# A mixture-of-experts kernel: three batches of the result summed during the last blocks, and a block list ordered for it

## The chip, the cores and the metric

The kernel runs on one core of a Trainium2 chip. The metric is the device time of one execution in microseconds (us); lower is better. Engines: TensorE (PE, with PEld for its weight loads), VectorE (DVE), ScalarE (ACT), GpSimd (POOL) and SyncE (SP), which here only issues DMAs.

## What is computed

x is [4, 512, 128] float32: four batches of 512 tokens.

```python
x = L0_attn_x
sa, ca, ga, sb, cb, gb = ...                    # from silu(c) @ wmod; |ga|, |gb| >= 0.25
h = _layernorm(x) * (1 + ca) + sa
x = x + ga * attention(h)                       # 16 heads of 8, then @ Wo + bo
h = _layernorm(x) * (1 + cb) + sb
x = x + gb * ffn(h)
# ffn: logits = h @ router_w.T over 8 experts, the top 2 with softmax weights;
#      expert(h) = gelu(h @ w1.T + b1) @ w2.T + b2, 512 hidden; weighted sum of the two
```

## The kernel before, in words

Attention runs in 16 groups `G` (4 batches by 4 groups of 4 heads), each of 8 steps. The router of a batch runs among the groups of the next one; the last batch's router runs among the first expert blocks (`last_batch`, L1024, on VectorE). Each token of each batch is entered twice, by expert, into a table in DRAM, `slots_scr`, with eight indirect DMAs a batch from GpSimd (`enter`, L581); each expert has a region of rows of its own there, filled in the order of the batches.

The expert stage takes the table in blocks of 128 rows, `BLOCKS` = 39, enough for any choice of experts. It runs all blocks in one loop on every engine. For block `i`:

- SyncE loads the rows into `xb` (`load_rows`, L365, the DMA at L381), six buffers, so the load of block i waits for the result of block i-6 (`yb_r`).
- TensorE transposes it (`turn_block`, L1260), multiplies with `w1` (`expand`, L1275, matmuls at L1282), ScalarE applies GELU (L745), TensorE multiplies with `w2` (`contract`, L1286, matmuls at L1292). The order on TensorE is expand(i), transpose(i+1), contract(i-1).
- VectorE copies the row numbers out of the block (`keep_x`, L988, its first copy at L991), copies the transposed block (L996), picks the expert's `w1` (`pick_w1`, L999, copy at L1005) two blocks ahead, and adds `b2` to the result (`add_b2`, L1016, at L1020).
- ScalarE weighs the result into `yb`, six buffers (L753), and GpSimd scatters its rows by token to `y_scr` in DRAM (`scatter_y`, L592, DMA at L595), one semaphore `y_w` for each buffer.

Which expert a block belongs to and where it starts is worked out on VectorE in two lists. `PART[0]`, the first `FULL` = 17 blocks, is listed during group 14 from the counts after three batches (`list_blocks(0, ...)`) and holds only full blocks. `PART[1]`, the other 22, is listed in three steps in iterations 9, 10 and 11 (`LIST_AT`): `count_blocks` (rows of each expert, then blocks, then their running sum `cum`), `pass_experts` (`over` = "block number >= cum", 22 blocks by 8 experts; its sum over the experts is the block's expert) and `first_slots` (the start row from `over` and `skip`). Its loads wait on SyncE for all entries of the last batch (`ent_w`, L368), for `start_r`, and for the padding rows (`pad_w`). The engines read the expert numbers in registers eight at a time (`LOADS`), at L1010 on VectorE.

After the loop SyncE waits for the scatters of all 39 blocks (L428), loads `y_scr` in four DMAs of 512 KB, one a batch, into `y_room` (the old `probs`, L430), and the sum `x + gb * (y0 + y1)` runs as three operations of 128x512 a batch: batches 0, 2, 3 on VectorE (L1071, then L225 and L226 in `gated_sum`), batch 1 on GpSimd (L642, L225, L226). A store of 256 KB follows for each (L435), in the order 0, 2, 1, 3. SyncE, like every engine, works through its own queue in order; `link` makes an operation wait for the one before on the same engine.

## Time and profile before

| | us |
|---|---|
| median of 3 runs | 356.11 |
| lowest, highest | 355.9, 360.1 |
| the profiled execution, time | 355.33 |
| the profiled execution, span | 353.5 |
| TensorE busy (share of the span) | 287.7 (81%) |
| VectorE busy | 247.9 (70%) |
| ScalarE busy | 230.0 (65%) |
| GpSimd busy | 173.3 (49%) |
| mean granted clock of TensorE | 0.933 |

The time is the device's for the whole execution; the span runs from the first to the last instruction of the profiled one. The granted clock is a share of the full 2.4 GHz; 0.50 is the lower level, 1.2 GHz. In the rows below `out<-in` names tiles, xN counts merged instructions, and `[0.48 <-DVE xbT L996]` is idle time ahead of an instruction and what ended it.

### The profile page before, as it was taken

The numbers are of one execution on the slowest core, as the hardware profiler recorded it, in microseconds if no ns is written. First come the engines' busy times: TensorE is split into PE (matmuls) and PEld (weight loads), VectorE is DVE, ScalarE is ACT, GpSimd is POOL, SyncE is SP. The second block draws the span as 40 slices with busy tenths as digits, with TensorE's granted clock in tenths as the row PEclk, the third lists the DMA queues.
The fourth block names the chain that finished last, engine by engine and source line by source line (L and its number), as shares of the span: only waits on it lengthen the run. The fifth ranks groups of instructions, "written<-read, shape, count | busy, mean of one in ns | idle before, by whom it ended". The sixth has DMA issues, their size and how long they took to land.

```text
span 353.5 us, 7649 instructions
## 1 busy us (share of the span) xinstructions
PE 287.7 (81%) x2507; PEld 153.9 (44%) x2507; DVE 247.9 (70%) x553; ACT 230.0 (65%) x522; POOL 173.3 (49%) x268
## 2 busy tenths in 40 slices
PE   2828779996999996999999999988978699899600
PEld 1614222221232321232322323337968689899500
DVE  5664988996899995889899896416758335445226
ACT  1433258996787875878789878966676638677500
POOL 6127650778706377606355064711627765454512
PEclk9988988999899996999999999999999969999955
DMA  6245023111421221443244211620214222121085
GB/s 194 76 137 151 3 91 98 49 49 46 135 80 59 76 66 45 137 145 113 77 134 138 63 61 32 219 69 9 62 32 114 78 76 64 53 67 52 18 210 146
DMA packets 34278, 31.15 MB, mean 88 GB/s; under 512 B 5167, under 2 KB 27827, under 8 KB 34240
## 3 DMA queue, kind: packets, MB, share of 16 engines
q1 hardware_dynamic: 31968, 26.43, 25.9%
q0 software_dynamic: 2272, 4.24, 3.4%
q8 instruction: 21, 0.34, 0.4%
q14 instruction: 17, 0.14, 0.1%
HBM read 17.50 MB, written 12.62 MB: 85 GB/s over the span
## 4 chain that ended last, share of the span: by engine, by line
PE 52%; DVE 19%; POOL 7%; issue 7%; ACT 7%; DMA 4%; DVEq 1%; SPq 1%; POOLq 0%; ACTq 0%
PE pv L1164 13%; PE ring L1148 7%; PE mxp L1282 7%; DVE mcol L852 7%; PE mxp L1292 7%; PE mxp L1137 5%; ACT probs L720 4%; PE ring L1105 3%; PE ring L1178 2%; DMA probs<-y_scr 2%; POOL slots_scr L588 1%; POOL w_all L511 1%; ACT o_sb L682 1%; PE ring L1193 1%; DVEq L1010 1%
## 5 line engine op out<-in xcount | busy, mean ns | idle before, releaser
L852 DVE TENSOR_REDUCE mcol<-mxp 128x2 f32<-128x1024 f32 x128 | 149.1, 1220 | 18.1 <-PE mxp L1137 17.2
L720 ACT ACTIVATE probs<-ring 128x512 f32<-128x512 f32 x256 | 139.0, 595 | 28.8 <-PE ring L1148 26.6
L1164 PE MATMUL pv<-probs,vcur 128*32 128x256 f32 x1024 | 83.6, 400 | 1.8 <-ACT o_sb L682 1.8
L1148 PE MATMUL ring<-qs,ks 51*128 51x512 bf16 x256 | 79.9, 392 | 2.1 <-DVE attn L861 0.9
L1137 PE MATMUL mxp<-ks,qs 48*128 48x512 bf16 x256 | 72.9, 394 | 8.3 <-DVE mcol L852 8.0
L595 POOL DMA_INDIRECT y_scr<-yb,dest x39 | 39.2, 1005 | 36.2 <-ACT yb L753 24.1
L745 ACT ACTIVATE g_sb<-mxp,w_blk 128x128 f32<-128x128 f32 x156 | 44.4, 368 | 6.9 <-PE mxp L1282 5.6
L1282 PE MATMUL mxp<-xbT,w_blk 128*128 128x128 f32 x312 | 43.2, 283 | 5.3 <-DVE xbT L996 3.1
L1292 PE MATMUL mxp<-w_all,g_sb 128*128 x312 | 43.2, 284 | 2.3 <-ACT g_sb L745 2.3
L1164 PEld LDWEIGHTS pv<-probs,vcur 128*32 128x32 f32 x1024 | 20.8, 109 | 53.6 <-issue 42.3
L1282 PEld LDWEIGHTS mxp<-xbT,w_blk 128*128 128x128 f32 x312 | 38.8, 195 | 7.2 <-DVE xbT L996 6.5
L1292 PEld LDWEIGHTS mxp<-w_all,g_sb 128*128 128x128 f32 x312 | 39.6, 199 | 2.7 <-issue 2.7
L588 POOL DMA_INDIRECT slots_scr<-h2c,pos x32 | 31.5, 986 | 13.2 <-issue 8.3
L1148 PEld LDWEIGHTS ring<-qs,ks 51*128 51x128 bf16 x256 | 17.1, 94 | 44.9 <-ACT probs L720 20.1
L753 ACT ACTIVATE yb<-yc,xb 128x128 f32<-128x128 f32 x39 | 15.7, 403 | 23.4 <-DVE yc L1020 20.4
L522 POOL CAST mneg<-mcol 128x16 bf16<-128x16 f32 x16 | 3.1, 196 | 47.3 <-DVE mcol L852 46.5
L996 DVE COPY xbT<-ring 128x128 f32<-128x128 f32 x39 | 11.3, 289 | 18.4 <-PE ring L1263 18.4
L1020 DVE TENSOR_TENSOR yc<-mxp,b_row 128x128 f32<-128x128 f32 x39 | 11.3, 289 | 15.4 <-PE mxp L1292 15.4
L1005 DVE COPY w_blk<-w_all 128x516 f32 x39 | 17.1, 440 | 6.3 <-issue 5.0
L1137 PEld LDWEIGHTS mxp<-ks,qs 48*128 48x128 bf16 x256 | 13.5, 94 | 18.1 <-DVE mcol L852 14.7
L499 POOL COPY vcur<-v_all 128x128 f32<-128x128 f32 x16 | 4.6, 289 | 26.5 <-PE pv L1164 26.5
L859 DVE RECIPROCAL rden<-ring 128x16 f32<-128x16 f32 x16 | 4.1, 255 | 14.0 <-PE ring L1178 13.1
(187 smaller groups left out, 316.1 us busy)
## 6 DMA issues: line engine op xcount, KB each, us to landing
q_scr<-parts_q SPq DMA_DIRECT2D x24, 128.0 KB
k_scr<-parts_k SPq DMA_DIRECT2D x24, 128.0 KB
ks<-k_scr SPq DMA_DIRECT2D x32, 96.0 KB, 2.2
qs<-q_scr SPq DMA_DIRECT2D x32, 96.0 KB, 2.3
xb<-slots_scr SPq DMA_DIRECT2D x39, 65.0 KB, 1.8
w_all<-in_w1b SPq DMA_DIRECT2D x8, 258.0 KB
w_all<-in_w2T SPq DMA_DIRECT2D x8, 256.0 KB
probs<-y_scr SPq DMA_DIRECT2D x4, 512.0 KB, 6.2
```

What stands on the lines that cost most here:

```text
L588: pool.indirect_dma_start(slots_scr, bass.IndirectOffsetOnAxis(ap=pos[d % 2][:, k:k + 1], axis=0), h2c[:, n, t, :], None).then_inc(ent_w[d ...
L595: pool.indirect_dma_start(y_scr, bass.IndirectOffsetOnAxis(ap=dest[:, i:i + 1], axis=0), yb[i % XR][:], None, bounds_check=2 * TOK - 1, oo ...
L720: act.activation(probs[:, kt, j, :], bank("sc", NS * G + n)[:], ACT.Exp, scale=EXP_SCALE).then_inc(p_ready, 1)
L745: last = act.activation(g_sb[i % 2][:, P * f:P * (f + 1)], hp[i % 2][:, P * f:P * (f + 1)], ACT.Gelu, bias=w1_blk[i % WR][:, FF + f:FF + f ...
L753: act.activation(yb[i % XR][:], yc[i % 2][:], ACT.Copy, scale=xb[i % XR][:, E + 1:E + 2]).then_inc(yb_r, 1)
L852: dve.tensor_reduce(mcol[G % 2][:, :, u], mxp[u % 2][:], AX_X, ALU.max, negate=True).then_inc(mx_used, 1)
L1005: dve.tensor_copy(w1_blk[i % WR], w1_all[:, bass.ds(expert[i] * WB, WB)]).then_inc(w1_r, 1)
L1137: last = pe.matmul(mxp[u % 2][:, a, :], qs[g][rows, pr, P * qt:P * (qt + 1)], ks[g][rows, pr, :], start=True, stop=True)
L1148: pe.matmul(bank("sc", NS * G + n)[:], ks[g][rows, pr, P * kt:P * (kt + 1)], qs[g][rows, pr, :], start=True, stop=True).then_inc(sc_ready, 1)
L1164: last = pe.matmul(pv[32 * j:32 * (j + 1), cols], vcur[G % 2][:, kt, j, :], probs[:, kt, j, cols], start=kt == 0 and c == 0, stop=kt == TT ...
L1282: last = pe.matmul(hp[i % 2][:, P * f:P * (f + 1)], w1_blk[i % WR][:, P * f:P * (f + 1)], xbT[i % 2][:], start=True, stop=True)
L1292: last = pe.matmul(y, g_sb[i % 2][:, P * f:P * (f + 1)], w2_all[:, bass.ds(e * (FC * E) + f * E, E)], start=f == 0, stop=f == FC - 1)
```

## The change

The second list is split by batch. `OLD` = 31 is the greatest number of blocks that rows of the first three batches can need. The second list now has 16 entries in place of 8: first, by expert, the blocks that hold rows of the first three batches and were not in the first list (`oldb - taken`), then, by expert, those with rows of the last batch alone (`nblk - oldb`). `over` has 16 columns in the second list, and the expert comes from a sum with weights (`step_e`: +1 for each passed entry, -7 at the eighth, so that the count starts again); the products go to a tile of their own, `picked`. What the second list needs of constants and bases (`turns`) is made at the end of the first list's last step.

SyncE reads batches 0, 1 and 2 of `y_scr` once the first 31 blocks are scattered, behind the loads of all blocks in its queue, and batch 3 once all are; every read is in two halves of 256 KB with a semaphore each. VectorE sums the halves of batch 0 in iterations 37 and 38, behind their `add_b2`, and after the loop the halves of batches 2 and 3, each as three operations of 128x256. GpSimd sums batch 1 whole, as before, behind its last scatter. The stores are 0, 2, 1, and batch 3 in two halves.

```diff
--- before.py
+++ after.py
@@ -81,9 +81,12 @@
     FULL = -(-(2 * (TOK - T) - NX * (P - 1)) // P)
     PART = [range(0, FULL), range(FULL, BLOCKS)]
+    OLD = (2 * (TOK - T) - NX) // P + NX
     LIST_AT = (9, 10, 11)
     PADS_AT = 15
     ENTER_AT = 7
+    FIRST_SUM = (37, 38)
     POOL_BATCH = 1
     LOADS = 8
     PAD = 2 * TOK
@@ -198,7 +201,15 @@
-        over = sb("over", [P, BLOCKS, NX])
+        over = sb("over", [P, BLOCKS, 2 * NX])
+        picked = sb("picked", [P, BLOCKS, 2 * NX])
+        oldb = sb("oldb", [P, NX])
...
@@ -216,14 +227,14 @@
         y_room = (probs[:].rearrange("p a h t -> p (a h t)")[:, 0:2 * NT * E]
                   .rearrange("p (b t n e) -> p b t n e", b=B, t=TT, n=2, e=E))
-        def y_of(b, n):
-            return y_room[:, b, :, n, :]
-        def gated_sum(engine, link, b):
-            xd = x_all[:, b * TT:(b + 1) * TT, :]
-            link(engine.tensor_tensor(y_of(b, 0), y_of(b, 0), gb_row[:, b:b + 1, :].broadcast_to((P, TT, E)), ALU.mult))
-            return engine.tensor_tensor(xd, xd, y_of(b, 0), ALU.add)
+        def gated_sum(engine, link, b, tiles):
+            n, rows = tiles.stop - tiles.start, y_room[:, b, tiles]
+            xd = x_all[:, b * TT + tiles.start:b * TT + tiles.stop, :]
+            link(engine.tensor_tensor(rows[:, :, 0, :], rows[:, :, 0, :], rows[:, :, 1, :], ALU.add))
+            link(engine.tensor_tensor(rows[:, :, 0, :], rows[:, :, 0, :], gb_row[:, b:b + 1, :].broadcast_to((P, n, E)), ALU.mult))
+            return engine.tensor_tensor(xd, xd, rows[:, :, 0, :], ALU.add)
         mxp = [psum(f"mxp{r}", [P, 2, T]) for r in range(2)]
@@ -265,7 +276,7 @@
         xbT_ps = sem("xbT_ps"); xbT_r = sem("xbT_r"); h_ps = sem("h_ps"); w1_r = sem("w1_r"); g_r = sem("g_r")
         yb_ps = sem("yb_ps"); yc_r = sem("yc_r"); yb_r = sem("yb_r")
         y_w = [sem(f"y_w{r}") for r in range(XR)]
-        y_in = [sem(f"y_in{b}") for b in range(B)]
+        y_in = [[sem(f"y_in{b}{h}") for h in range(2)] for b in range(B)]
         fin_r = [sem(f"fin_r{b}") for b in range(B)]; out_w = sem("out_w")
@@ -379,6 +390,17 @@
                         if i >= XR:
                             sp.wait_ge(yb_r, i - XR + 1)
                         sp.dma_start(xb[i % XR][:], slots_scr[bass.ds(values[i - a], P), :]).then_inc(xb_in[i % XR], 16)
+            def load_y(batches, blocks):
+                for r in range(XR):
+                    sp.wait_ge(y_w[r], 16 * len(range(r, blocks, XR)))
+                for b in batches:
+                    rows = y_scr[2 * T * b:2 * T * (b + 1), :].rearrange("(r p) e -> p r e", p=P)
+                    for h in range(2):
+                        half = slice(TT * h, TT * (h + 1))
+                        sp.dma_start(y_room[:, b].rearrange("p t n e -> p (t n) e")[:, half], rows[:, half]).then_inc(y_in[b][h], 16)
             def store_pads():
@@ -424,17 +446,19 @@
             load_rows(0)
             sp.wait_ge(pad_w, 16 * (NX + 1))
             load_rows(1)
-            for r in range(XR):
-                sp.wait_ge(y_w[r], 16 * len(range(r, BLOCKS, XR)))
-            for b in range(B):
-                sp.dma_start(y_room[:, b].rearrange("p t n e -> p (t n) e"),
-                             y_scr[2 * T * b:2 * T * (b + 1), :].rearrange("(r p) e -> p r e", p=P)).then_inc(y_in[b], 16)
-            for b in sorted(range(B), key=lambda b: b + 1.5 * (b == POOL_BATCH)):
-                sp.wait_ge(fin_r[b], 1)
+            load_y(range(B - 1), OLD)
+            load_y((B - 1,), BLOCKS)
+            for b, halves in ((0, 2), (2, 2), (POOL_BATCH, 1)):
+                sp.wait_ge(fin_r[b], halves)
                 sp.dma_start(out[b].rearrange("(t p) e -> p t e", p=P),
                              x_all[:, b * TT:(b + 1) * TT, :]).then_inc(out_w, 16)
-            sp.wait_ge(out_w, 16 * B)
+            for h in range(2):
+                sp.wait_ge(fin_r[B - 1], h + 1)
+                half = slice(TT // 2 * h, TT // 2 * (h + 1))
+                sp.dma_start(out[B - 1].rearrange("(t p) e -> p t e", p=P)[:, half],
+                             x_all[:, (B - 1) * TT:B * TT, :][:, half]).then_inc(out_w, 16)
+            sp.wait_ge(out_w, 16 * (B + 1))
         @block.gpsimd
@@ -638,9 +662,9 @@
             for i in range(ENTER_AT, BLOCKS):
                 scatter_y(i)
-            pool.wait_ge(y_in[POOL_BATCH], 16)
-            link(pool.tensor_tensor(y_of(POOL_BATCH, 0), y_of(POOL_BATCH, 0), y_of(POOL_BATCH, 1), ALU.add))
-            gated_sum(pool, link, POOL_BATCH).then_inc(fin_r[POOL_BATCH], 1)
+            for h in range(2):
+                pool.wait_ge(y_in[POOL_BATCH][h], 16)
+            gated_sum(pool, link, POOL_BATCH, slice(0, TT)).then_inc(fin_r[POOL_BATCH], 1)
         @block.scalar
@@ -924,42 +948,68 @@
                     dve.tensor_copy(end_u[:], run[:, B - 1 + r, :]).then_inc(end_r, 1)
                 link(dve.tensor_tensor(cnt[:], run[:, B - 1 + r, :], base_e[:], ALU.subtract))
-                link(dve.tensor_scalar(cntu[:], cnt[:], float((P - 1) * r), None, ALU.add))
+                if r == 0:
+                    to_blocks(oldb[:], P - 1)
+                    to_blocks(nblk[:], 0)
+                    link(dve.tensor_tensor_scan(cum[:], ones_e[:], nblk[:], 0.0, ALU.mult, ALU.add))
+                else:
+                    to_blocks(nblk[:], P - 1)
+                    link(dve.tensor_tensor(n2[:, 0:NX], oldb[:], taken[:, 0:NX], ALU.subtract))
+                    link(dve.tensor_tensor(n2[:, NX:2 * NX], nblk[:], oldb[:], ALU.subtract))
+                    link(dve.tensor_tensor_scan(cum2[:], ones2[:], n2[:], 0.0, ALU.mult, ALU.add))
+            def to_blocks(dst, more):
+                link(dve.tensor_scalar(cntu[:], cnt[:], float(more), None, ALU.add))
                 link(dve.tensor_scalar(cntu[:], cntu[:], 7, None, ALU.logical_shift_right))
-                link(dve.tensor_copy(nblk[:], cntu[:]))
-                if r == 1:
-                    link(dve.tensor_tensor(nblk[:], nblk[:], taken[:, 0:NX], ALU.subtract))
-                link(dve.tensor_tensor_scan(cum[:], ones_e[:], nblk[:], 0.0, ALU.mult, ALU.add))
+                link(dve.tensor_copy(dst, cntu[:]))
+            def turns():
+                link(dve.memset(base2[:], float(NX * REGION)))
+                link(dve.tensor_scalar(base2[:, 0:NX], iota_e[:], float(REGION), None, ALU.mult))
+                link(dve.tensor_tensor(base2[:, NX:2 * NX], base2[:, 0:NX], oldb[:], ALU.add))
+                link(dve.tensor_tensor(base2[:, 0:NX], base2[:, 0:NX], taken[:, 0:NX], ALU.add))
+                link(dve.memset(ones2[:], 1.0))
+                link(dve.memset(step_e[:], 1.0))
+                link(dve.memset(step_e[:, NX - 1:NX], float(1 - NX)))
             def pass_experts(r):
-                link(dve.tensor_scalar(skip[:], nblk[:], -1.0, float(REGION), ALU.mult, ALU.add))
-                if r == 1:
-                    link(dve.tensor_tensor(skip[:], skip[:], taken[:, 1:NX + 1], ALU.add))
-                    link(dve.tensor_tensor(skip[:], skip[:], taken[:, 0:NX], ALU.subtract))
                 a, n = PART[r].start, len(PART[r])
-                shape = (P, n, NX)
-                link(dve.tensor_tensor(over[:, 0:n], iota_b[:, 0:n].rearrange("p (i o) -> p i o", o=1).broadcast_to(shape),
-                                       cum[:].rearrange("p (o e) -> p o e", o=1).broadcast_to(shape), ALU.is_ge))
-                link(dve.tensor_reduce(eidf[:, 0:n], over[:, 0:n], AX_X, ALU.add))
+                if r == 0:
+                    link(dve.tensor_scalar(skip[:], nblk[:], -1.0, float(REGION), ALU.mult, ALU.add))
+                    shape = (P, n, NX)
+                    link(dve.tensor_tensor(over[:, 0:n, 0:NX], iota_b[:, 0:n].rearrange("p (i o) -> p i o", o=1).broadcast_to(shape),
+                                           cum[:].rearrange("p (o e) -> p o e", o=1).broadcast_to(shape), ALU.is_ge))
+                    link(dve.tensor_reduce(eidf[:, 0:n], over[:, 0:n, 0:NX], AX_X, ALU.add))
+                else:
+                    link(dve.tensor_tensor(skip2[:], base2[:, 1:2 * NX + 1], base2[:, 0:2 * NX], ALU.subtract))
+                    link(dve.tensor_tensor(skip2[:], skip2[:], n2[:], ALU.subtract))
+                    shape = (P, n, 2 * NX)
+                    link(dve.tensor_tensor(over[:, 0:n], iota_b[:, 0:n].rearrange("p (i o) -> p i o", o=1).broadcast_to(shape),
+                                           cum2[:].rearrange("p (o e) -> p o e", o=1).broadcast_to(shape), ALU.is_ge))
+                    link(dve.tensor_tensor(picked[:, 0:n], over[:, 0:n],
+                                           step_e[:].rearrange("p (o e) -> p o e", o=1).broadcast_to(shape), ALU.mult))
+                    link(dve.tensor_reduce(eidf[:, 0:n], picked[:, 0:n], AX_X, ALU.add))
                 dve.tensor_scalar(eid[:, a:a + n], eidf[:, 0:n], float(NX - 1), None, ALU.min).then_inc(eid_r, 1)
             def first_slots(r):
                 a, n = PART[r].start, len(PART[r])
-                link(dve.tensor_tensor(over[:, 0:n], over[:, 0:n],
-                                       skip[:].rearrange("p (o e) -> p o e", o=1).broadcast_to((P, n, NX)), ALU.mult))
-                link(dve.tensor_reduce(startf[:, 0:n], over[:, 0:n], AX_X, ALU.add))
+                m, jump = ((NX, skip), (2 * NX, skip2))[r]
+                link(dve.tensor_tensor(picked[:, 0:n, 0:m], over[:, 0:n, 0:m],
+                                       jump[:].rearrange("p (o e) -> p o e", o=1).broadcast_to((P, n, m)), ALU.mult))
+                link(dve.tensor_reduce(startf[:, 0:n], picked[:, 0:n, 0:m], AX_X, ALU.add))
                 link(dve.tensor_tensor(startf[:, 0:n], startf[:, 0:n], iota_b[:, 0:n], ALU.add))
                 if r == 1:
-                    link(dve.tensor_scalar(startf[:, 0:n], startf[:, 0:n], taken[:, 0:1], None, ALU.add))
+                    link(dve.tensor_scalar(startf[:, 0:n], startf[:, 0:n], base2[:, 0:1], None, ALU.add))
                 link(dve.tensor_scalar(startf[:, 0:n], startf[:, 0:n], float(NX * REGION), float(P), ALU.min, ALU.mult))
                 dve.tensor_copy(startu[:, a:a + n], startf[:, 0:n]).then_inc(start_r, 1)
                 if r == 0:
                     link(dve.tensor_scalar(capped[:, 1:NX + 1], cum[:], float(FULL), None, ALU.min))
                     link(dve.tensor_tensor(taken[:, 0:NX], capped[:, 1:NX + 1], capped[:, 0:NX], ALU.subtract))
+                    turns()
             take_dve = {"o": normalise, "y": add_y, "lg": choose, "px": place}
@@ -1064,12 +1114,14 @@
                     pick_w1(i + 2)
                 if i > 0:
                     add_b2(i - 1)
-            for b in range(B):
-                if b == POOL_BATCH:
-                    continue
-                dve.wait_ge(y_in[b], 16)
-                link(dve.tensor_tensor(y_of(b, 0), y_of(b, 0), y_of(b, 1), ALU.add))
-                gated_sum(dve, link, b).then_inc(fin_r[b], 1)
+                if i in FIRST_SUM:
+                    h = FIRST_SUM.index(i)
+                    dve.wait_ge(y_in[0][h], 16)
+                    gated_sum(dve, link, 0, slice(TT // 2 * h, TT // 2 * (h + 1))).then_inc(fin_r[0], 1)
+            for b in (2, B - 1):
+                for h in range(2):
+                    dve.wait_ge(y_in[b][h], 16)
+                    gated_sum(dve, link, b, slice(TT // 2 * h, TT // 2 * (h + 1))).then_inc(fin_r[b], 1)
         @block.tensor
```

## Rows read from the trace of the kernel before

**Rows 1.** Chain of waits, in order of time (start us, us, what), its end.
```profile
334.67 2.09 DMA y_scr<-yb,dest
336.88 0.39 SPq L430
...
350.02 0.69 DVE x_all L226
```

**Rows 2.** Timeline (start us, us, engine line), TensorE and VectorE, last blocks.
```profile
326.60 0.27 PE L1263 MATMUL ring<-ident,xb 128*128 128x128 f32 x1
...
328.50 0.27 PE L1263 MATMUL ring<-ident,xb 128*128 128x128 f32 x1
...
329.81 0.29 DVE L1020 TENSOR_TENSOR yc<-mxp,b_row 128x128 f32<-128x128 f32 x1 [0.71 <-PE mxp L1292]
...
331.60 0.29 DVE L1020 TENSOR_TENSOR yc<-mxp,b_row 128x128 f32<-128x128 f32 x1 [1.50 <-PE mxp L1292]
...
333.17 0.29 DVE L1020 TENSOR_TENSOR yc<-mxp,b_row 128x128 f32<-128x128 f32 x1 [1.28 <-PE mxp L1292]
```

**Rows 3.** Timeline of SyncE's queue: the loads of the last 24 blocks.
```profile
273.12 50.32 SPq L381 DMA_DIRECT2D xb<-slots_scr  x24
```

**Rows 4.** Window 342 to 343 (last number GB/s); landing times of L430, then L435.
```profile
342.00:343.00 1.00, 0.00 (x0) 0.00 (x0) 0.97 (x2) 0.00 (x0) 0.04 (x1) 0.50 1.22 290
...
DMA to landing us min/median/max: 4.2/6.2/7.0
...
DMA to landing us min/median/max: 2.3/2.6/3.8
```

**Rows 5.** Timeline of the sums at the end, VectorE and GpSimd.
```profile
341.12 0.69 DVE L1071 TENSOR_TENSOR probs<-probs 128x512 f32<-128x512 f32 x1 [7.65 <-DMA probs<-y_scr]
...
342.96 1.42 POOL L642 TENSOR_TENSOR probs<-probs 128x512 f32<-128x512 f32 x1 [7.30 <-DMA probs<-y_scr]
...
345.80 1.59 POOL L226 TENSOR_TENSOR x_all<-x_all,probs 128x512 f32<-128x512 f32 x1
346.30 1.64 DVE L225 TENSOR_TENSOR probs<-probs,mod_row 128x512 f32<-128x512 f32 x1
```

**Rows 6.** GpSimd's scatters: one in the timeline; L595 from 275 us on (ns min/median/max).
```profile
247.49 1.44 POOL L595 DMA_INDIRECT y_scr<-yb,dest  x1 [0.20 <-ACT yb L753]
...
L595 POOL DMA_INDIRECT y_scr<-yb,dest x32: 982/982/1201, 277.9 to 334.7; - x32
```

**Rows 7.** Timeline of TensorE around the second list's steps and block 17.
```profile
262.71 1.15 PE L1292 MATMUL mxp<-w_all,g_sb 128*128 x8 [1.83 <-ACT g_sb L745]
...
271.01 1.16 PE L1282 MATMUL mxp<-xbT,w_blk 128*128 128x128 f32 x8 [0.48 <-DVE xbT L996]
...
283.02 0.47 PE L1263 MATMUL ring<-ident,xb 128*128 128x128 f32 x1 [3.05 <-DMA xb<-slots_scr]
...
285.75 2.05 PE L1282 MATMUL mxp<-xbT,w_blk 128*128 128x128 f32 x8 [0.46 <-issue]
...
290.36 0.27 PE L1263 MATMUL ring<-ident,xb 128*128 128x128 f32 x1
```

**Rows 8.** Timeline of VectorE: behind the first list, and in the second.
```profile
231.93 0.26 DVE L859 RECIPROCAL rden<-ring 128x16 f32<-128x16 f32 x1 [5.04 <-PE ring L1178]
...
264.66 0.19 DVE L927 TENSOR_SCALAR cntu<-cnt 128x8 uint32<-128x8 f32 x1
...
267.13 0.34 DVE L943 TENSOR_TENSOR over<-iota_b,cum 128x176 f32<-128x176 f32 x1
```

**Rows 9.** Waits of SyncE's queue (us in total, times, longest), 250 to 335 us.
```profile
SPq L368 <- DMA slots_scr<-h2c,pos: 4.3, 1, 4.3
```

**Rows 10.** Timeline of GpSimd: the first entry of the last batch.
```profile
267.59 1.12 POOL L588 DMA_INDIRECT slots_scr<-h2c,pos  x1 [0.83 <-POOL h2c L579]
```

**Rows 11.** Busy time by window: PE, PEld, DVE, ACT, POOL, PEclk, DMA share, GB/s.
```profile
262.71:266.00 3.29, 3.05 (x25) 2.85 (x25) 1.76 (x11) 2.72 (x10) 2.29 (x4) 1.00 0.16 44
...
283.02:290.36 7.34, 6.88 (x35) 6.60 (x36) 2.37 (x9) 1.80 (x6) 4.92 (x5) 0.57 0.27 86
```

More of the change, by code:

```diff
@@ L200, in build @@
         iota_b = sb("iota_b", [P, BLOCKS])
-        over = sb("over", [P, BLOCKS, NX])
+        over = sb("over", [P, BLOCKS, 2 * NX])
+        picked = sb("picked", [P, BLOCKS, 2 * NX])
+        oldb = sb("oldb", [P, NX])
+        n2 = sb("n2", [P, 2 * NX])
+        cum2 = sb("cum2", [P, 2 * NX])
+        skip2 = sb("skip2", [P, 2 * NX])
+        base2 = sb("base2", [P, 2 * NX + 1])
+        step_e = sb("step_e", [P, 2 * NX])
+        ones2 = sb("ones2", [P, 2 * NX])
         eidf = sb("eidf", [P, BLOCKS])
```

## The prediction, written before the result was known

> **What bounds the kernel now.** I read the engines' shares, then the chain of waits, then the timeline of the stretches that the diff touches. TensorE is busy for 81% of the span, but that mean hides two stages. The last 16 us hold no expert work: the last result block starts on its way at 334.67, lands 2.09 us later, SyncE issues the read of batch 0 at 336.88, and VectorE's last sum starts at 350.02 and runs 0.69 us [rows 1]. From its end to the end of the span, 353.5, are 2.8 us: the last store. The stage before runs at TensorE's pace: the transpositions of two consecutive blocks start at 326.60 and 328.50, so 1.90 us a block, and the last three results reach VectorE at 329.81, 331.60 and 333.17 [rows 2]. So work added to VectorE costs nothing where it fits between these, and a microsecond taken out of the last stretch is one of the span. All sums are made against the profiled execution: span 353.5, time 355.33, so 1.83 us lie outside the span; it is 0.78 us below the median of 356.11.
>
> **The change part by part.**
>
> *1. Earlier reads of batches 0 to 2.* They now wait for 31 of the 39 blocks. The 31st is eight before the last; at 1.90 us each its scatter starts near 334.67 - 15.2 = 319.5 and lands 2.1 us later, before 322.5 even with the short stalls of the stage. On SyncE's queue the reads stand behind the last block load, whose issue ends at 273.12 + 50.32 = 323.44 [rows 3]; that decides. Reads move 290 GB/s when several are under way, and the first of four 512 KB reads took 4.2 us from issue to landing [rows 4]; 512 KB at 290 GB/s is 1.8, so 2.4 us are latency. Half a batch then takes 2.4 + 0.9 = 3.3 us: batch 0's first half is there at about 326.8, and all six halves (1.5 MB) by 323.5 + 2.4 + 5.4 = 331.3. Beside them run the scatters of the last blocks, which have slack: a result buffer is used again six blocks (11.4 us) later and a scatter needs 2.1. I take 0; without that cover the burst holds the last scatter by its own 5.4 us at most.
>
> *2. Batch 0 summed in iterations 37 and 38.* One half is three VectorE operations of 128x256. The trace has none; one of 128x128 takes 0.29 [rows 2] and one of 128x512 takes 0.69 [rows 5], so by the slope 0.42 each, and three with steps of 0.03 make 1.35 (bounds: 0.9 and 2.1, three of either neighbour). The first half starts behind block 36's result add, at 330.10, and ends at 331.45, before 331.60. The second goes from 331.90 to 333.25, against 333.17: +0.1 on the last block; behind it on VectorE stands only that last result add. GpSimd writes the scatters' descriptors in the same time: beside VectorE's 128x512 operations one scatter took 1.44 us against a median of 0.98 [rows 6], so up to 0.46 more for the last scatter, which batch 2's sums (333.5 to 336.2) now accompany. Bounds 0 and 0.9 (the second with the upper bound of a half); I take 0.3 for both effects. The Trainium skill ("SBUF — State Buffer", Who interferes with whom) says that a VectorE operation with two SBUF inputs contends with a GpSimd instruction that reads SBUF, not with one that only writes it, and infers that descriptor generation is spared. By that rule this term would be the 0.1 alone; the row of 1.44 us speaks against it.
>
> *3. What is left at the end.* SyncE issues batch 3's first half at 336.88 + 0.3 = 337.2. It lands 3.3 later, at 340.5, the second half 0.9 later, at 341.4. VectorE sums from 340.5 to 341.85 and from 341.85 to 343.2. GpSimd sums batch 1 meanwhile: it is free at 334.97 + 0.98 = 335.95 and its three operations took from 342.96 to 347.39 [rows 5], 4.4 us, so it ends at 340.4, just ahead of batch 3. The stores of batches 0, 2 and 1 are issued before batch 3's and are through by then. The last store is half as large; by the 290 GB/s that saves 0.4 of its 2.8. I keep 2.8 (bounds 2.4, and 3.8 as the longest landing of a store [rows 4]). The end moves from 353.5 to 346.0: -7.5.
>
> *4. The second list.* Its steps in iterations 9, 10 and 11 are on the path: TensorE waits for VectorE's copy of the transposed block, 0.48 us at 271.01 after the last step [rows 7]. A small list operation costs 0.19 and a step of 0.02; one of 128x176 costs 0.34 [rows 8], and the 176 further elements of a 128x352 one, by the slope between 0.29 and 0.69 (384 elements), 0.18. Step 9: one more small operation, +0.21. Step 10: one small one less (-0.21), two grown (+0.36), one new of 0.52 + 0.03: +0.70. Step 11: two grown, +0.36. Together TensorE is 1.3 us later at 271, some 1.2 by 279 (bounds 0.9 and 1.6).
>
> This delay is covered. At block 17, the first of the second list, TensorE idles for 3.05 us until 283.02, for that block's rows [rows 7]. SyncE had waited 4.3 us for the entries of the last batch [rows 9], which GpSimd issues one behind the other from 267.59 on [rows 10], started by block 6's scatter and its own weights and not by the list. So block 17 starts at 283.02 all the same and the idle shrinks to about 1.85 us. Were that cover gone, the cost would be 1.2.
>
> *5. What the shorter idle does to the clock.* Over the 3.05 us the granted clock falls: it is 0.57 on average from 283.02 to 290.36, most of it at the lower level of 1.2 GHz, while after the 1.83 us idle that ends at 262.71 it is 1.00 [rows 7, 11]. The transpositions at 283.02 and 290.36 are two blocks apart, 7.34 us. At the full level I count 0.27 (transposition), 0.90 (eight matmuls, half of a period's rest), 0.46 (the expert numbers loaded, the idle at 285.75 [rows 7]) and 0.90 to the next one, and 1.90 to the one after: 4.5. So 2.8 us are to be had if the clock stays up, and 0 if it falls as before. The nearest row, 1.83 us against 1.85, says that it stays; I take -2.8.
>
> *6. The first list and the tables for the second.* Ten more small operations, 2.1 us, ahead of an idle of VectorE of 5.04 us that ends at 231.93 [rows 8]; nobody waits for them there. Cost 0 (2.1 at most, if the idle were gone). The `picked` tile and the added semaphores cost nothing that a row would show.
>
> **The sum:** -7.5 - 2.8 = -10.3, so 355.33 - 10.3 = 345.0 us.
>
> **The rivals.**
>
> *A, the clock falls all the same*, after 1.85 us of idleness: 355.33 - 7.5 = 347.8, which is 2.1% below before. For it: the new idle is no shorter than the one that left the clock up, and one such row is little. Against it: that row.
>
> *B, the sums get in each other's way.* A 128x512 sum of VectorE took 1.64 us beside GpSimd's sums against 0.69 alone [rows 5]. If descriptor writing slows VectorE's halves likewise (3.1 in place of 1.35), iterations 37 and 38 each push the next add by 1.6, and GpSimd's batch 1, pushed as well, meets batch 3 on VectorE (+2.7): 345.0 + 5.9 = 350.9, and 353.7 with the clock falling. Against it: beside descriptor writing it was the scatter that grew [rows 6].
>
> *C, loads and stores share the wires at the end*: batch 3's second half beside the stores of batches 0 and 2 (512 KB, 1.8 us at 290 GB/s) lands 1.8 later, of which 0.45 is slack: 346.4 (or 349.2 with A).
>
> *D, slower than before: a late batch 0.* VectorE takes its queue in order, so it stands in iteration 37 until batch 0's first half has landed; behind it stand the last two result adds, their scatters and all the rest. From 330.1 on each microsecond of lateness is one of the span, and from 340.4 on the kernel is slower than before. If the reads were in fact held until block 36's scatter (begun near 331.3, landed 333.4), the half would land at 336.7, 6.6 us late: 351.6. If the burst also served batch 0 last (+4.5): 356.1, and 358.9 with A. Against it: SyncE is free at 323.44.
>
> *E, the list is not in the order that the reads rely on*, so that 31 blocks are not enough for three batches: some rows would be read before they are written, and the time would be the forecast's all the same, since the wait is on a count of blocks. It needs no chance of its own.
>
> **How the numbers follow.** The forecast (steps 4 and 5 both hold, with or without C) 0.50; A 0.33; B 0.10; D 0.04; a stall that I don't see 0.03. The predicted time is the forecast's 345.0. The range for 8 in 10 takes in the forecast with the short store, no scatter delay and up to 1 us more from a cleaner restart at block 17 (-1.7: 343.3) and A with C (+1.4: 349.2). A measurement of this kernel tells about 2% from no change, 7.1 us: the forecast is beyond that nearly always (0.48 of its 0.50), A by little (0.21 of 0.33), B and the rest seldom (0.04), so faster 0.73; D with A, and half of the unseen stall, make slower 0.03; same 0.24.
>
> **What would show it.** Right: the first reads of results issued near 323.5 and landed before the sum of iteration 37; the last results still 1.5 to 1.9 us apart; the last sum's end some 6 us after batch 3's first read is issued; TensorE's idle at block 17 near 1.85 us, and a granted clock of 1.00 in the 7 us behind it. Wrong: a clock near 0.57 there (A), a half of a batch summed in over 2 us (B), VectorE idle ahead of the sum in iteration 37 (D), or block 17 starting later than 283, which would say that TensorE waits for the list there and not for the entries.

## The result and the profile after

The changed kernel has a median of 351.22 us over 20 executions (348.51 to 356.33); the kernel before, in the same series, 356.49 us (355.4 to 360.7, 20 executions). The ratio is 0.9857 with a 95% interval of 0.983 to 0.9884: 1.4% faster, about 5 us, where 345.0 us and 10 us were forecast. The median lies outside the stated range of 343.3 to 349.2. Executions of one kernel spread over 5 to 8 us, as TensorE's clock falls at other instants in each; the ratio leaves the slowest out, so ratio and medians can differ by some tenths of a per cent. The profiled execution took 348.51 us, with a span of 346.7: 6.8 less than the one before, and the fastest of its series. Its traces have to be read stretch by stretch.

The chain that ended last, in order of time, from the last scatter on (start us, us, what), answers to [rows 1]:

```profile
335.28 2.37 DMA y_scr<-yb,dest
...
337.77 3.00 DMA probs<-y_scr
...
340.79 0.44 DVE probs L235
...
342.96 0.43 DVE x_all L237
```

One read of half a batch and two halves of sums stand where four reads and three batches' sums stood. From the start of the last scatter to the end of the span: 346.7 - 335.28 = 11.4 us, against 353.5 - 334.67 = 18.8. The timeline of the same end, VectorE, GpSimd and SyncE, answers to [rows 2, 3, 5]:

```profile
324.27 14.41 SPq L403 DMA_DIRECT2D probs<-y_scr  x8
...
330.62 0.41 DVE L235 TENSOR_TENSOR probs<-probs 128x256 f32<-128x256 f32 x1
...
332.20 0.29 DVE L1070 TENSOR_TENSOR yc<-mxp,b_row 128x128 f32<-128x128 f32 x1 [0.25 <-PE mxp L1344]
...
333.31 0.42 DVE L237 TENSOR_TENSOR x_all<-x_all,probs 128x256 f32<-128x256 f32 x1
...
333.78 0.29 DVE L1070 TENSOR_TENSOR yc<-mxp,b_row 128x128 f32<-128x128 f32 x1
...
335.28 1.23 POOL L619 DMA_INDIRECT y_scr<-yb,dest  x1 [0.60 <-issue]
...
336.15 1.95 DVE L237 TENSOR_TENSOR x_all<-x_all,probs 128x256 f32<-128x256 f32 x1
```

The first early read is issued at 324.27, 0.8 us behind the forecast instant (0.33 of which the attention stage already had). The sum of iteration 37 waits for nothing. The two result adds are 1.58 us apart, as before (1.57): the sums in the loop cost the last result nothing that shows. The last scatter took 1.23 us for its descriptors, 0.25 more than the median of 0.98 [rows 6], with VectorE's sums beside it. That the sums cause it is not shown: the scatter before it has sums beside it too and took 0.98, and block 31's, with none beside it, takes 1.23 here and 1.20 in the kernel before. The last VectorE operation of batch 2 needed 1.95 us in place of 0.42, beside GpSimd's first sum, and nobody waited for it. Of the three batches that are read early, batch 0 alone is summed beside the last blocks: batch 2's sums start at 333.99, behind the last result add, and batch 1's at 336.51, behind the last scatter.

TensorE's timeline around the second list's last steps and block 17 answers to [rows 7]; the two windows behind it (columns as in [rows 11]) are from block 17's transposition to its first `w1` matmul, and from there to block 19's transposition:

```profile
269.65 1.16 PE L1334 MATMUL mxp<-xbT,w_blk 128*128 128x128 f32 x8 [0.81 <-DVE xbT L1046]
...
272.36 1.16 PE L1334 MATMUL mxp<-xbT,w_blk 128*128 128x128 f32 x8 [0.55 <-DVE xbT L1046]
...
283.45 0.33 PE L1315 MATMUL ring<-ident,xb 128*128 128x128 f32 x1 [2.34 <-DMA xb<-slots_scr]
...
286.28 1.97 PE L1334 MATMUL mxp<-xbT,w_blk 128*128 128x128 f32 x8 [1.48 <-issue]
...
290.77 0.27 PE L1315 MATMUL ring<-ident,xb 128*128 128x128 f32 x1
```
```profile
283.45:286.28 2.83, 1.35 (x9) 1.13 (x10) 1.32 (x5) 0.72 (x3) 2.22 (x3) 1.00 0.39 110
286.28:290.77 4.49, 4.49 (x25) 4.49 (x26) 0.98 (x4) 1.40 (x5) 2.67 (x3) 0.62 0.23 72
```

Here the forecast fails. The idle did shrink, from 3.05 to 2.34 us, and the first 2.8 us behind it ran at the full clock; yet the stretch from block 17 to 19 takes 7.32 us against 7.34. In the part at full clock TensorE stands idle for 1.48 us ("issue": it waits for nothing that the profile shows) where 0.46 was counted on, and then the clock falls all the same.

### The profile page after: what moved, and what is told of

It is laid out like the page before. It is cut to its first block, busy times and chain, and to the rows that moved or that the text cites. A ratio compares the mean times of both kernels' runs of the same rounds, so it can differ in the third digit from the quotient of the medians.

```text
span 346.7 us, 7678 instructions
## 1 busy us (share of the span) xinstructions
PE 286.6 (83%) x2507; PEld 152.8 (44%) x2507; DVE 251.0 (72%) x573; ACT 230.0 (66%) x522; POOL 173.2 (50%) x268
## 4 chain that ended last, share of the span: by engine, by line
PE 52%; DVE 19%; ACT 7%; issue 7%; POOL 7%; DMA 4%; DVEq 1%; SPq 1%; POOLq 0%; ACTq 0%
PE pv L1216 13%; PE ring L1200 7%; PE mxp L1334 7%; DVE mcol L876 7%; PE mxp L1344 7%; PE mxp L1189 6%; ACT probs L744 4%; PE ring L1157 3%; PE ring L1230 2%; POOL w_all L535 1%; ACT o_sb L706 1%; PE ring L1245 1%; POOL slots_scr L612 1%; PE ring L1260 1%; DVEq L1060 1%
## 5 line engine op out<-in xcount | busy, mean ns | idle before, releaser
L1344 PE MATMUL mxp<-w_all,g_sb 128*128 x312 | 42.2, 279 | 2.3 <-ACT g_sb L769 2.3
L1344 PEld LDWEIGHTS mxp<-w_all,g_sb 128*128 128x128 f32 x312 | 38.7, 195 | 2.7 <-issue 2.7
L546 POOL CAST mneg<-mcol 128x16 bf16<-128x16 f32 x16 | 3.2, 197 | 47.3 <-DVE mcol L876 46.8
L1315 PE MATMUL ring<-ident,xb 128*128 128x128 f32 x39 | 10.8, 278 | 2.3 <-DMA xb<-slots_scr 2.3
```

What stands on the lines that cost most here:

```text
L1344: last = pe.matmul(y, g_sb[i % 2][:, P * f:P * (f + 1)], w2_all[:, bass.ds(e * (FC * E) + f * E, E)], start=f == 0, stop=f == FC - 1)
```

## The experiments

Theory 1: the longer list steps leave TensorE so little to do that the clock falls more often, and this is the lost part. Theory 2: the early reads and sums cost it. Theory 3, formed after the first four runs: the delay of the list is covered, and a few executions drew a bad share of low clock.

For each trace I read five instants: the first transposition of a block, block 17's, block 19's, the start of the last scatter, the end of the span. The four differences for all traces that the text draws on (us; "n" is the median of all timed executions with their number):

```text
run                first  first-17  17-19  19-scatter  scatter-end   median (n)
before             237.6   45.4     7.34    44.3        18.8
before_look        244.1   46.8     5.74    44.1        18.9
before_look2       237.6   45.4     7.31    44.3        18.9
before_look3       242.3   45.4     7.36    44.3        18.8
before_look4       241.9   45.4     7.32    44.3        19.0
before_look5       242.4   45.6     7.24    44.3        18.8
before_delay       242.2   46.0     7.11    44.3        19.0         356.07 (12)
before_first_list  237.6   45.5     7.32    44.4        18.9         357.8  (10)
before_enter6      241.9   42.5     5.19    44.3        18.7         354.07 (10)
list_only          237.8   45.1     5.66    44.6        18.9         359.12 (12)
late_reads         242.0   45.1     5.65    44.6        19.0         358.42 (12)
after              237.9   45.5     7.32    44.5        11.4         351.22 (20)
after_look         242.1   45.2     5.58    44.5        11.5
after_again        241.9   47.4     7.24    44.4        11.5         350.69 (6)
list_spread        238.3   45.6     7.22    44.4        11.4         350.16 (6)
sum_late           238.1   45.1     5.67    44.6        12.1         350.9  (4)
experts_early      242.0   46.8     3.98    44.0        11.4         349.15 (4)
enter6             243.9   45.6     5.16    44.4        11.4         351.95 (6)
enter6_spread      241.3   45.9     5.15    44.6        11.4         347.08 (6)
both_shorter       242.4   46.3     4.03    44.0        11.4         349.07 (4)
```

**1. The changed kernel again**, unaltered. 

> The changed kernel once more, unaltered. Its profiled run (348.5) was the fastest of its twenty, whose median is 351.2. Theory 1 (the longer list steps of iterations 9 to 11 leave TensorE so little to do there that the clock falls in many executions) and theory 2 (the early reads and sums cost the rest) both expect a ratio of 0.983 to 0.988 again. Should the profiled execution be one of the usual ones, theory 1 expects a granted clock of 0.50 somewhere between 260 and 283 us that the fastest one does not have; theory 2 expects block results more than 1.9 us apart behind 324 us.

Ratio 0.9794 (0.9725 to 0.9863). The granted clock was at its lower level for 3.4 us from 268.5 on, as theory 1 expects, and the stretch up to block 17 took 47.4 us; the last results were not spread out, against theory 2. But the clock was low for 3.4 us from 224.1 and from 244.6 on as well, before the second list's first step, and the kernel before shows the same three falls in one of its traces (run 9): the sign does not tell theory 1 from chance.

**2. The new lists alone.** The end (reads, sums, stores) is that of before.

```diff
-            load_y(range(B - 1), OLD)
-            load_y((B - 1,), BLOCKS)
+            for r in range(XR):
+                sp.wait_ge(y_w[r], 16 * len(range(r, BLOCKS, XR)))
+            for b in range(B):
+                sp.dma_start(y_room[:, b].rearrange("p t n e -> p (t n) e"),
...
```

> The new lists with the end as it was before: all four batches read after the last block, whole, summed whole. Theory 1: slower than before by 1 to 3 us (ratio 1.003 to 1.008), the part of the forecast gain that was lost. Theory 2: no difference to before (within 0.5 us), the delay of the list being covered at block 17.

Ratio 0.9992 (0.9931 to 1.0053): no difference by the ratio. By all executions there is one: the median of its 12 is 359.12 against 356.43, which lies in the 1 to 3 us of theory 1, and eight of them took over 358.8 us, against four of 23 of the kernel before. Its trace, of one of its two shortest executions (353.84), shows the cover: from the first block to the 17th 45.1 us, no more than before (45.4).

**3. All reads behind the last block, halves kept.**

```diff
-            load_y(range(B - 1), OLD)
-            load_y((B - 1,), BLOCKS)
+            load_y(range(B), BLOCKS)
```

> The changed kernel, but all reads of results wait for the last block, and batch 0 is summed after the loop; halves kept. The eight halves land one behind the other as before, VectorE's last half needs 1.35 in place of 2.1 us and the last store is half as large: by either theory 1 to 2.5 us faster than the run with the new lists alone. So the rest of the gain, some 5 us, belongs to the early reads; theory 2 would have this run lose less than 4 us against the changed kernel.

Ratio 1.0035 (0.9992 to 1.0077), and 19.0 us from the last scatter to the end, as before. The expected 1 to 2.5 us from halves alone are a miss: in its chain of waits batch 2's first half, the fifth in SyncE's queue, lands at 346.84, four halves of sums stand behind it, and GpSimd's sums slow the first of them (1.38 and 1.36 us for 128x256). So all 7.4 us of the end belong to the early reads and sums. Theory 2 is refuted.

**4. The list steps in iterations 9, 11 and 13** (`LIST_AT`). 

> The changed kernel with the three steps of the second list in iterations 9, 11 and 13 in place of 9, 10 and 11, so that TensorE has a whole block between two delays. Theory 1: 1 to 3 us faster than the changed kernel (348 to 350 median). Theory 2: the same as the changed kernel. The list is then ready near 276 us, still ahead of the entries (279.5), so block 17 starts at 283 by both.

Ratio 0.9798 (0.9737 to 0.9859) beside 0.9794 for run 1 on the same chip. That speaks against theory 1's 1 to 3 us, but weakly, as the intervals reach 2.2 and 2.5 us to each side. The idle at block 17 was 2.00 us and the clock fell.

**5. The delay alone.**

```diff
                 if i in LIST_AT:
                     list_blocks(1, LIST_AT.index(i))
+                    for _ in range((1, 3, 2)[LIST_AT.index(i)]):
+                        link(dve.tensor_copy(spare[:], iota_b[:]))
```

> The kernel before, with one, three and two VectorE copies of 128x39 that nobody reads behind its list steps of iterations 9, 10 and 11 (about 0.2 us each, 1.2 in all): the delay of the new list without anything else of it. Theory 1 (TensorE's longer idles there cost more than the stall at block 17 gives back, because the clock falls more often): a median 1 to 2.5 us above the kernel before, as the run with the new lists alone had. Theory 3 (a few executions drew a bad share of low clock, and the delay itself is covered): within 0.7 us of before. By both, the time from the first transposition to block 17's stays at 45.0 to 45.6 us where the clock stays up.

Ratio 0.9983 (0.9953 to 1.0014), median 356.07 against 356.53: the delay is covered, and theory 1's 1 to 2.5 us lie outside the interval. The stretch to block 17 took 46.0 us, over the expected 45.6; the block's load took 2.35 us there in place of 1.9. Its chain of waits into block 17:

```profile
281.37 2.28 DMA slots_scr<-h2c,pos
...
283.80 1.92 SPq L374
...
285.89 2.35 DMA xb<-slots_scr
...
288.28 0.33 PE ring L1266
```

The last entry lands, SyncE loads the start rows into registers (1.92 us), then loads the block: nothing of VectorE is in it.

**6. and 7. The last batch entered behind scatter 5** (`ENTER_AT` = 6), in the kernel before and in the changed one. 

> The kernel before, but GpSimd enters the last batch after scatter 5 in place of scatter 6, so some 3.3 us earlier. If block 17 waits for those entries, and TensorE's expert numbers take 2.8 us from that transposition on whatever the clock, then the 3.05 us idle ahead of block 17 goes to below 1 us, block 17 to 19 takes 5.6 us in place of 7.3, and the median is 2.5 to 4 us below before. If block 17 waits for something else, it is unchanged. ScalarE's wait for the scatter of block 6 may take 1 us of it back.

> The changed kernel with the same earlier entries. There is now less of a stall to cover the longer list: the list's 1.2 us is no longer hidden. Gain against the changed kernel: 1.5 to 3.5 us in the median (347 to 349), a smaller one than for the kernel before by 0.5 to 1.2 us.

Ratios 0.9902 (0.9859 to 0.9945) and 0.9777 (0.9711 to 0.9844). In the kernel before the stretch to block 17 shrinks from 45.4 to 42.5 us and 17 to 19 to 5.19, and the median falls by 2.5 us, the lower end of what was expected: block 17 does wait for the entries. In the changed kernel nothing is gained that shows beside run 1's 0.9794; its median, 351.95 of six, misses the expected 347 to 349. In its trace the stretch to block 17 takes 45.6 us, with the clock low for 3.4 us from 270.5 on.

**8. Both: entries behind scatter 5 and steps in 9, 11 and 13.** 

> The changed kernel with earlier entries and the list steps in iterations 9, 11 and 13. The list is ready near 276 us, and the entries land near 277, so neither waits for the other; TensorE's idles at the list steps stay. Theory 1: at or up to 1 us below the run with earlier entries alone. Theory 3: equal to it.

Ratio 0.9751 (0.9697 to 0.9806), median 347.08 against 356.53: well below the kernel before, and with an interval clear of the changed kernel's 0.983 to 0.9884, though not of run 1's. Its median is 4.9 us below run 7's, where 0 to 1 was expected; their ratios overlap, so what the spread steps add is open.

**9. and 10. One more trace of each kernel.** 

> The kernel before, unaltered, for a second trace. If executions of one kernel differ only in when the clock falls, the time from the last scatter's start to the end of the span is 18.8 us again, block 19's transposition to the last scatter 44.3, and block 17 to 19 either 7.3 (clock fallen) or 5.7 us (clock up).

> The changed kernel, unaltered, for a third trace. Last scatter to the end 11.4 us again; the first transposition to block 17's 45.5 us, or 47.4 where the clock falls in that stretch; block 17 to 19 as for the kernel before. Were the usual executions' missing 1.5 us lost to the early reads, block 19 to the last scatter would be over 45.5.

The kernel before took 361.31 us, with the clock up from block 17 to 19 (5.74 us) and low for 3.4 us each from 226.3, 246.8 and 270.7 on, the stretch to block 17 being 46.8 us. So a fall near the second list's steps does not need the longer list.

The changed kernel took 350.58 us, one of its frequent times. Its clock stays up behind an idle of 2.04 us (timeline, then the window from block 17 to its first `w1` matmul and the one to block 19):

```profile
287.30 0.33 PE L1315 MATMUL ring<-ident,xb 128*128 128x128 f32 x1 [2.04 <-DMA xb<-slots_scr]
...
290.01 1.13 PE L1334 MATMUL mxp<-xbT,w_blk 128*128 128x128 f32 x8 [1.36 <-issue]
```
```profile
287.30:290.01 2.71, 1.35 (x9) 1.13 (x10) 1.11 (x5) 1.00 (x4) 1.97 (x2) 1.00 0.37 104
290.01:292.88 2.87, 2.87 (x26) 2.87 (x27) 0.98 (x4) 1.40 (x5) 2.13 (x3) 1.00 0.27 75
```

The first 2.7 us are what they were at the lower clock (2.73 in [rows 7], 283.02 to 285.75). Only the second part shrinks, so a clock that stays up is worth 7.3 - 5.6 = 1.7 us and not 2.8.

**11. Batch 0 summed behind the loop**, its read early. 

> The changed kernel with batch 0 summed after the loop, ahead of batch 2, instead of in iterations 37 and 38; its read stays early. VectorE is idle for 2.7 us ahead of batch 3's first half, and the two halves of batch 0 need 2.7 us. If the sums in the loop hold nothing up and bring nothing, the last scatter to the end stays at 11.3 to 11.8 us. If the sums in the loop matter, it grows by the 2.7 us that they need.

Ratio 0.9863 (0.9775 to 0.9951); 12.1 us from the last scatter to the end, between the two forecasts: VectorE was busy without a break until 343.3, as GpSimd's sums stretched three of its halves' operations to 1.95, 1.48 and 1.36 us. So the sums in the loop are worth 0.7 us.

**12. TensorE's expert numbers loaded one block earlier.**

```diff
                 if i < BLOCKS:
-                    part = PART[i >= FULL]
-                    if (i - part.start) % LOADS == 0:
-                        experts_from(i, part.stop)
                     expand(i)
                 if i + 1 < BLOCKS:
+                    part = PART[i + 1 >= FULL]
+                    if (i + 1 - part.start) % LOADS == 0:
+                        experts_from(i + 1, part.stop)
                     turn_block(i + 1)
```

> The changed kernel, but TensorE loads the next eight expert numbers ahead of the transposition of the block that needs them first, so at block 17 during its idle. If the 2.8 us from block 17's transposition to its first w1 matmul are that load and not the clock, they shrink to 1.2 to 1.5 (VectorE's copy and eight matmuls lie between) and block 17 to 19 takes 3.9 to 4.6 us with the clock up, and the median is 1 to 2 us below the changed kernel (349 to 350). If the clock is what costs there, the 7.3 us stay.

Ratio 0.9791 (0.97 to 0.9882), median 349.15. From block 17's transposition to its first `w1` matmul 1.19 us in place of 2.8, and 3.98 to block 19: the 2.8 us were the load of numbers, which can't start while TensorE's queue waits for the block.

```profile
288.76 0.33 PE L1315 MATMUL ring<-ident,xb 128*128 128x128 f32 x1 [1.52 <-DMA xb<-slots_scr]
...
289.95 1.06 PE L1334 MATMUL mxp<-xbT,w_blk 128*128 128x128 f32 x8
```

**13. to 15. The first list's additions alone, and traces of the kernel before.**

```diff
                     link(dve.tensor_tensor(taken[:, 0:NX], capped[:, 1:NX + 1], capped[:, 0:NX], ALU.subtract))
+                    for _ in range(10):
+                        link(dve.tensor_copy(spare[:], iota_e[:]))
```

> The kernel before with ten VectorE copies of 128x8 behind its first list, about 2 us, as the first list's additions. If these are covered by VectorE's 5 us idle there, the median is within 0.7 us of before and the frequent time of 355.8 us is among its executions. If they shift the clock's falls in the attention stage, the median is 1 to 3 us above before.

> The kernel before, unaltered, for a trace of one of its most frequent executions (355.8 us), if it draws one. If these differ from the changed kernel's frequent ones (350.7) by the end alone, the first block is transposed at 239 to 240 us and nothing falls from there to the last scatter; the changed kernel's traces have it at 238 or 242. If the list costs the rest, the first transposition is at about 242 as in the changed kernel's frequent execution and the expert stage is 2 us shorter than there.

> The kernel before, unaltered. If it draws the frequent execution of 355.8 us: last scatter to the end 18.8 us, so the last scatter starts at 335.1, half a microsecond later than in the first trace; with the expert stage at 95.4 us (no fall) the first block is transposed at 239.7, with 97.1 (fall at block 17) at 238.1.

Ratio 1.0031 (0.997 to 1.0092) for the additions, median 357.8 of 10 against 356.3 of 13: inconclusive. None of the four further traces of the kernel before (two more, `before_look3` and `before_look5`, were taken with the same expectation) caught its most frequent execution of 355.8 us.

**16. Runs 8 and 12 together.** 

> The changed kernel with the last batch entered behind scatter 5, list steps in iterations 9, 11 and 13, and TensorE's expert numbers loaded one block earlier. The stall at block 17 is gone, and with it most of what the earlier load of numbers hid: VectorE's own load of numbers, 1.1 us of TensorE's idle, is next. So 0 to 1 us below the run with earlier entries and spread steps: a median of 346.5 to 349, 7.5 to 10 us below before.

Ratio 0.968 (0.9544 to 0.9817), median 349.07 of four. The 1.1 us of idle for VectorE's load are not found at block 17: TensorE's idle there is 0.85 us ("issue"), ahead of the transposition. Both this and run 8 are faster than the kernel before and than the changed one as first measured (0.983 to 0.9884), but not clear of run 1's interval; which of the two is the faster, the intervals leave open.

## Why the prediction was wrong

**Bound and method: right.** The end was the place to look, and all of its 7.4 us is found again in each of the eight traces with early reads and sums in the loop.

**Steps 1 to 3, the early reads and the end: right.** Forecast from last scatter to end: 346.0 - 334.97 = 11.0; measured 11.4. The half costs 0.42 an operation (forecast 0.42), a half lands 3.0 us after its issue (3.3), the scatter took 0.25 us more (part of the 0.3). The rule of the Trainium skill ("SBUF — State Buffer", Who interferes with whom) would have had descriptor writing spared; the traces do not settle it. The last scatter takes 1.23 to 1.24 us in all nine traces with sums beside it and 0.98 in the other eleven, but the scatter before it stays at 0.98 beside the same sums, and block 31's reaches 1.20 without them. Where it has a VectorE operation with two SBUF inputs contend with a GpSimd one that reads SBUF, the trace agrees: 1.95 us for VectorE's beside GpSimd's sum.

**Step 4, the second list: the cover right, a term off, and the whole cost open.** VectorE's operations of 128x352 took 0.52 to 0.53 (forecast 0.52). Block 17 waits for the entries, and the delay alone (run 5) moves nothing. The idle shrank to 2.34 us in the profiled execution and to 1.45 to 2.04 in the other seven traces with the new second list and entries as before, where 1.85 was forecast. But that steps 4 and 6 cost nothing in all is not borne out: the two runs with the new lists and the old end are slower over all their executions (below).

**Step 5, the clock: this step failed.** It took one row (1.83 us of idleness, clock up) as deciding, and sized the gain at 2.8. Of the eight traces of step 4, the clock stayed up through block 17 to 19 in `list_only`, `late_reads`, `after_look`, `sum_late` and `experts_early` (idle 1.52 to 2.04 us) and fell in `after` (2.34), `list_spread` (2.00) and `after_again` (1.45): the length of the idle alone doesn't decide it. And where it stays up the gain is 1.7 us, since 2.7 of the 7.3 us are TensorE's load of expert numbers, at any clock; the 0.46 us idle of [rows 7] was the end of that load showing behind slow matmuls, not its whole length. The count for the full clock (its terms add up to 4.43, not 4.5) had 0.27 + 0.90 + 0.46 = 1.63 us up to block 17's first `w1` matmul, where 2.71 were measured, and 0.90 + 1.90 = 2.80 behind it, where 2.87 were. The kernel before, too, keeps its clock there in some executions (`before_look`, after an idle of 1.03 us), so in the medians even less than 1.7 can be had. Without step 5's 2.8 the forecast is rival A's 347.8, and the profiled execution, the fastest of its series, took 348.5: that they are close is in part luck.

**What remains open.** From A's 347.8 to the median of 351.2 there are 3.4 us. The forecast took 355.33 as the kernel before, the low end of its spread; against the median of 356.49 the same 7.5 us would give 349.0. The other 2.2 us lie in the rest of the kernel. The first block is transposed anywhere from 237.6 to 244.1 us in traces of the kernel before, by falls of the clock in the attention stage, which the change does not touch but for ten small operations of VectorE in and behind the first list. Pairs of like executions differ by the end alone (237.6 and 237.9: 6.8 us of span), or by the end and the 1.7 (`before_look4`, 241.9, 357.9 us of span, and `after_look`, 242.1, 348.8: 9.1). No such pair shows the loss, but all executions together do. The 24 executions with the new lists and the old end (runs 2 and 3) have a mean of 358.61 us, against 356.96 for the 23 of the kernel before beside them: 1.7 us more, with a standard error of 0.6. With 7.4 us off for the end this makes a gain of 5.7, and the means of the first series, 357.45 and 352.19, differ by 5.3. So the estimate is that the lost part comes with the new lists and not with the reads and sums. What in the lists costs it, no run shows. The delay of the second list does not (run 5's mean is 0.55 us below that of the kernel before, standard error 0.6). The first list's additions are inconclusive, and run 13 puts all ten behind that list, where in the changed kernel three stand ahead of its block numbers. Falls of 3.4 us each near 225, 245 and 269 us, all three, are in 5 of the 11 traces with the new second list and in 1 of the 9 with the old one, too few to tell a cause from chance.

Of the rivals, A names the step that failed, though the clock fell in three of the eight traces only. B, C and D did not occur: VectorE's halves in the loop took 0.41 to 0.43 an operation, batch 3's second half was never waited for, batch 0 was there in time.

## What to carry to other kernels

Reading back what is already complete while the last blocks still run took 7.4 us off an 18.8 us end, in every trace with the sums in the loop. The longer list's delay was hidden by an existing stall, but all executions together put some 1.7 us on the new lists, so a part that the traces show as covered still wants its own run with enough executions. Before counting a slow stretch as a matter of the clock, find what in it does not scale with the clock: a load of registers behind a wait shows in the trace as idleness "for nothing", and next to slow matmuls it hardly shows. Where executions of one kernel spread by more than a forecast term, compare like stretches of several traces, and forecast from the median execution, not from a fast one.

## What the runs showed of the hardware

The clock of TensorE falls at other instants in each execution of the same program: the first fall comes at 23.2, 21.5, 21.1, 20.6 and 21.2 us in traces of the kernel before, and with these the start of the expert stage moves by 6.5 us. With a register load of eight expert numbers TensorE needs 2.7 to 2.9 us from the release of its queue to the next `w1` matmul, 1.19 of which are there anyway. It is not free elsewhere: at block 25, where nothing waits for rows, TensorE idles for 1.17 us in the kernel before, until VectorE's copy of `w1`, and for 0.81 us with TensorE's load one block earlier (run 12). With the stall gone and the load in its place, the wait at block 17 is for VectorE's copy of `w1`, 1.14 us of TensorE's idle, behind an idle of VectorE of 2.05 us ("issue"), in the timeline of the changed kernel with earlier entries (run 7):

```profile
291.79 1.13 PE L1334 MATMUL mxp<-xbT,w_blk 128*128 128x128 f32 x8 [1.14 <-DVE w_blk L1055]
```
